# Second attention in loop turns of one batch that run into each other, and routed one-hots made eight columns at a time

## The diff under test

In the second attention one loop turn is now one batch: 128 units, `Fori(0, B - 1)` and an unrolled last batch, with the first 10 steps ahead of the loop. The steps of a turn run 8 units further, so that a turn holds the values and normalisations of the last tiles of the batch before it, and nothing is finished at a turn's end. `o_sb` becomes two tiles of half the width, stored on SyncE's queue instead of GpSimd's. The unrolled last batch leaves out the position scores of units that do not exist. In the routed stage VectorE makes both one-hots, for eight columns per instruction, and GpSimd makes none; `yg` serves as a fourth buffer for arriving weights; there are four instead of three buffers for sums; and the last outputs are stored from ScalarE's queue.

```diff
-    NT = 2 * NQ
+    NT = NG * NQ
     NU = NT * HG
-    NIT = NI // 2
+    GU = NQ * HG
+    HALF = NQ // 2
+    ROT = 2 * HG
+    SROT = 18
...
-    STEPS = range(LAG, NU + LAG)
+    def steps(last):
+        return range(ROT + LAG, NU + LAG + HG + 1 if last else NU + ROT + LAG)
...
+    SHORT = 2 * (2 * RT % NRING)
...
+    def bank_at(q):
+        n = (q - len(early)) % RT
+        return n % 2 if n < SHORT else (n - SHORT) % NRING
...
-        o_sb = m.sb("o_sb", [P, S])
+        o_sb = [m.sb(f"o_sb{s}", [P, HALF * P]) for s in range(2)]
...
-                def store_o(it, s):
-                    pool.wait_ge(o_done, it * NT + (NQ * (s + 1) + ONE))
-                    pool.sem_inc(passed)
-                    pool.dma_start(o_d[it * 2 + s, :, :], o_sb[:, :]).then_inc(o_stored, 16)
-                    pool.wait_ge(o_stored, it * 32 + 16 * (s + 1))
-                    pool.sem_inc(o_free)
...
+                def store_o(it, n):
+                    g, half = n // 2, n % 2
+                    sp.wait_ge(o_done, it * NT + (HALF * (n + 1) + ONE))
+                    sp.sem_inc(passed)
+                    sp.dma_start(o_d[it * NG + g, :, half * HALF * P:(half + 1) * HALF * P],
+                                 o_sb[half][:, :]).then_inc(o_stored[half], 16)
...
-                with pe.Fori(0, NIT) as it:
-                    for step in STEPS:
-                        x = step - LAG
-                        product(it, step)
-                        pe.wait_ge(probs_ready, it * NU + (x + 1))
-                        for item in in_step(step):
-                            into_ring(it, item)
-                        if x >= 4 and x % 4:
-                            values(it, x // 4 - 1, x % 4)
-                    for part in range(1, 4):
-                        values(it, NT - 1, part)
+                def step(it, u, last=False):
+                    x = u - LAG
+                    if u < NU or not last:
+                        product(it, u)
+                    if x >= 0:
+                        if x < NU or not last:
+                            pe.wait_ge(probs_ready, it * NU + (x + 1))
+                        for item in in_step(u, last):
+                            into_ring(it, item, last)
+                    if HG <= x and x % HG and (x < NU + HG or not last):
+                        values(it, x // HG - 1, x % HG, last)
...
+                for u in range(ROT + LAG):
+                    step(0, u)
+                with pe.Fori(0, B - 1) as it:
+                    for u in steps(False):
+                        step(it, u)
+                for u in steps(True):
+                    step(B - 1, u, True)
...
-    NG, NZ, NT = 4, 4, 3
-    NRING = 8
+    NG, NZ, NT = 4, 4, 4
+    NB = 8
+    TURNS = [c // NB for c in COLS]
...
-        w_ins = [z_sb[:, 0:KT, :], zz[:, 0:KT, :], xo[:, 0:KT, :]]
+        w_ins = [z_sb[:, 0:KT, :], zz[:, 0:KT, :], xo[:, 0:KT, :], yg[:, 0:KT, :]]
...
-                    pool.tensor_scalar(blks_hot[n % NRING][:, 0:BLOCKS[g]], iota1[:, 0:BLOCKS[g]],
-                                       blk1[:, n:n + 1], tokens[:, n // TOPK:n // TOPK + 1],
-                                       ALU.is_equal, ALU.mult).then_inc(blks_ready, 1)
...
-                    dve.tensor_scalar(rows_hot[n % NRING][:, :], iota1[:, :], row1[:, n:n + 1], None, ALU.is_equal)\
-                        .then_inc(rows_ready, 1)
+                def columns(g, n):
+                    q = TURN0[g] + n
+                    mine = slice(COL0[g] + n * NB, COL0[g] + (n + 1) * NB)
+                    N = BLOCKS[g]
+                    if q >= 2:
+                        dve.wait_ge(column_used, q - 1)
+                    dve.tensor_tensor(rows_hot[q % 2][:, :, :], wide(iota1[:, :], [P, NB, P], 1),
+                                      wide(row1[:, mine], [P, NB, P], 2), ALU.is_equal)
+                    then(dve.tensor_tensor(blks_hot[q % 2][:, :, 0:N], wide(iota1[:, 0:N], [P, NB, N], 1),
+                                           wide(blk1[:, mine], [P, NB, N], 2), ALU.is_equal))
+                    dve.tensor_tensor(blks_hot[q % 2][:, :, 0:N], blks_hot[q % 2][:, :, 0:N],
+                                      wide(of_column[:, mine], [P, NB, N], 2), ALU.mult).then_inc(rows_ready, 1)
...
-                    for c in range(COLS[0] // NE * e, COLS[0] // NE * (e + 1)):
-                        column(0, c)
+                    if 2 <= e < 2 + TURNS[0]:
+                        columns(0, e - 2)
...
+                for t in range(*GROUPS[1]):
+                    act.wait_ge(combined, t + 1)
+                    act.dma_start(out_d[t // 8, t % 8 * P:(t % 8 + 1) * P, :], xo[:, NT + t % NT, :])\
+                        .then_inc(out_stored[t % NT], 16)
```

More of the change, by code:

```diff
@@ L757, in parts, with passes @@
     def parts(u):
-        return u // (NU // 2) % 2, u // HG % NQ, u % HG, u // HG
+        return u // GU % 2, u // HG % NQ, u % HG, u // HG
+    def passes(it, g):
+        return it * (NG // 2) + g // 2
     def band(u):
@@ L788, in relative_block, with in_step @@
     NFILL = fills(NU - 1)
-    def in_step(step):
+    def in_step(step, last=False):
         x, w = step - LAG, step + ULAG
-        t = [("T", x, half) for half in range(2)]
-        up = [("U", w, c) for c in range(pieces(w)[0])]
+        t = [("T", x, half) for half in range(2)] if x < NU or not last else []
+        up = [("U", w, c) for c in range(pieces(w)[0])] if w < NU or not last else []
         return t[:1] + up[:1] + t[1:] + up[1:]
@@ L803, in again_rows, with slot, held @@
         return slice(g * DH, (g + 1) * DH)
-    STEPS = range(LAG, NU + LAG)
+    def steps(last):
+        return range(ROT + LAG, NU + LAG + HG + 1 if last else NU + ROT + LAG)
     AHEAD = LAG + ULAG
-    READ = AHEAD - RLAG
     early = [("U", w, c) for w in range(AHEAD) for c in range(pieces(w)[0])]
[L809 to L814, removed]
+    early += [item for step in range(LAG, ROT + LAG) for item in in_step(step)]
+    order = [early + [item for step in steps(last) for item in in_step(step, last)] for last in (False, True)]
+    RT = len(order[0]) - len(early)
+    SHORT = 2 * (2 * RT % NRING)
+    at = [{item: q for q, item in enumerate(items)} for items in order]
+    def bank_at(q):
+        n = (q - len(early)) % RT
+        return n % 2 if n < SHORT else (n - SHORT) % NRING
+    def slot(item, last):
+        return bank_at(at[last][item])
+    def held(item, last):
+        q = at[last][item]
+        same = [n for n in range(q) if bank_at(n) == bank_at(q)]
+        return order[last][same[-1]] if same else None
     def taker(item):
@@ L818, in taker @@
         return "dve" if n == 1 else "act"
-    taken = {item: sum(taker(i) == taker(item) for i in (early + turn)[:q + 1]) for item, q in at.items()}
-    before, total = ({who: sum(taker(i) == who for i in items) for who in ("act", "dve")}
-                     for items in (early, turn))
+    taken = [{}, {}]
+    for last in (False, True):
+        count = {"act": 0, "dve": 0}
+        for item in order[last]:
+            count[taker(item)] += 1
+            taken[last][item] = count[taker(item)]
+    total = {who: sum(taker(i) == who for i in order[0][len(early):]) for who in ("act", "dve")}
     with ExitStack() as ctx:
@@ L863, in relative_block @@
         rT_ready, o_done = m.sem("rT_ready"), m.sem("o_done")
-        o_stored, o_free = m.sem("o_stored"), m.sem("o_free")
+        o_stored = [m.sem(f"o_stored{s}") for s in range(2)]
         NC = 5
         primed = m.sem("primed")
-        from_one = slot_done + [added_done, o_done, o_free, filled] + list(left.values()) + u_stored
+        from_one = slot_done + [added_done, o_done, filled] + list(left.values()) + u_stored + o_stored
         with nc.Block() as block:
@@ L875, in _, with fill_beyond @@
                 pool.sem_inc(primed, 1)
-                def fill_beyond(it, r):
+                def fill_beyond(it, r, last):
                     if not has_beyond(r):
@@ L935, in _, with unit @@
+                def unit(it, r, last=False):
+                    fill_beyond(it, r, last)
+                    read_skewed(it, r)
+                    spread_next(it, r, last)
                 for n in range(16):
                     spread(0, 0, n // 8, n % 8)
[L937 to L947, removed]
@@ L948, in _ @@
-                for i in range(NADD):
-                    pool.wait_ge(add_loaded[i], 16 * len(range(i, NIT * NU + READ, NADD)))
+                for r in range(AHEAD):
+                    unit(0, r)
+                with pool.Fori(0, B - 1) as it:
+                    for r in range(AHEAD, NU + AHEAD):
+                        unit(it, r)
+                for r in range(AHEAD, NU):
+                    unit(B - 1, r, True)
             @block.sync
@@ L993, in _, with unit @@
                     load_part(0, 0, n)
[L994 to L1005, removed]
+                def store_o(it, n):
[4 more added lines that the diff above has]
```

(174 more changed lines are left out.)

108 lines of the change are left out of this document (53 added, 55 removed).

## What the kernel has to compute

```python
# B=4, S=1024, D=512, 16 heads of 32, float32 in and out
c = cond_attention(x, mask, idx, u_prev)          # first attention, biased by a prior
x = x + attn(c)                                   # second attention, below
x = x + ffn(adapter(x, language_ids))             # adapter, then the routed stage, below

def attn(x):                                      # per batch and head, d = 32
    Q, K, V = x@Wq.T + bq, x@Wk.T + bk, x@Wv.T + bv
    rel_pos = clip(pos[:, None] - pos[None, :] + 511, 0, 1022)
    scores = (Q@K.T + einsum('bhid,ijd->bhij', Q, rel_table[rel_pos])) / sqrt(d)
    return (softmax(scores) @ V) @ Wo.T + bo

def ffn(x):                                       # 8 experts, each token goes to its best two
    vals, ids = top_k(x @ gate_w.T, 2)
    return sum_k softmax(vals)[k] * (x @ weight[ids[k]])
```

## Baseline

| | us |
|---|---|
| median of 3 runs | 4445.35 |
| profiled execution, its own time | 4441.94 |
| its span | 4440.3 |
| TensorE matmul busy | 3851.9 (87%) |
| VectorE busy | 3033.5 (68%) |
| ScalarE busy | 2567.8 (58%) |
| GpSimd busy | 1044.4 (24%) |
| mean granted TensorE clock | 0.942 |

### Profiler output for the unedited kernel

How to read it: one execution, slowest core, us unless ns; L and a number is a source line. 1 busy time by engine, 2 the same in 40 slices (tenths; PEclk the granted TensorE clock), 3 DMA queues, 4 the chain that set the end, 5 groups by cost and what they waited for, 6 DMA issues and landing times. The chain is left out here.

```text
span 4440.3 us, 107753 instructions
## 1 busy us (share of the span) xinstructions
PE 3851.9 (87%) x33894; PEld 2896.6 (65%) x33894; DVE 3033.5 (68%) x5668; ACT 2567.8 (58%) x4644; POOL 1044.4 (24%) x1473
## 2 busy tenths in 40 slices
PE   6579799999999969996989898999889896884994
PEld 2267677787777757774666666666666664664773
DVE  9833289899899973233878787878778775775334
ACT  2422188788788862221767776777767674442331
POOL 2600000000000000002444344444444443003345
PEclk8789999999999989998999999999999998996997
DMA  2255565554554623335989999999999996433468
GB/s 73 95 181 178 157 173 133 142 152 132 144 148 128 159 91 123 120 130 159 329 290 324 292 320 299 322 294 317 303 295 331 290 323 214 138 123 115 147 218 299
DMA packets 383778, 910.75 MB, mean 205 GB/s; under 512 B 69378, under 2 KB 139778, under 8 KB 383042
## 3 DMA queue, kind: packets, MB, share of 16 engines
q1 hardware_dynamic: 311090, 603.58, 42.2%
q0 software_dynamic: 72080, 299.81, 22.1%
HBM read 509.10 MB, written 394.04 MB: 203 GB/s over the span
## 5 line engine op out<-in xcount | busy, mean ns | idle before, releaser
L1106 DVE CUSTOM_DVE_ANT_0 ab_scores<-ab_scores,ab_added 128x1024 f32<-128x1024 f32 x514 | 632.6, 1231 | 304.0 <-PE ab_scores L1175 236.2
L617 DVE CUSTOM_DVE_ANT_0 aa_scores<-aa_scores,aa_added 128x1024 f32<-128x1024 f32 x512 | 629.0, 1229 | 104.6 <-PE aa_scores L680 101.2
L584 ACT ACTIVATE aa_prob<-aa_scores,aa_negmax 128x1024 f32<-128x1024 f32 x512 | 570.6, 1115 | 144.4 <-DVE aa_negmax L617 137.3
L1155 PE MATMUL ab_bank<-ab_ident,ab_prob 128*128 128x128 f32 x4096 | 632.4, 278 | 23.1 <-DVE ab_probT L1124 15.9
L1048 ACT ACTIVATE ab_prob<-ab_scores,ab_negmax 128x1024 f32<-128x1024 f32 x514 | 572.8, 1114 | 125.7 <-DVE ab_negmax L1106 118.7
L1163 PE MATMUL ab_bank<-ab_r,ab_q 128*128 128x384 f32 (+2 forms) x1174 | 533.9, 464 | 91.9 <-ACT ab_probT L1024 24.8
L1155 PEld LDWEIGHTS ab_bank<-ab_ident,ab_prob 128*128 128x128 f32 x4096 | 509.4, 142 | 144.5 <-DVE ab_u_sb L1093 31.3
L691 PE MATMUL aa_bank<-aa_ident,aa_prob 128*128 128x128 f32 x4096 | 536.0, 274 | 0.8 <-DVE aa_probT L634 0.8
L691 PEld LDWEIGHTS aa_bank<-aa_ident,aa_prob 128*128 128x128 f32 x4096 | 482.4, 141 | 72.3 <-issue 2.2
L900 POOL DMA_DIRECT2D ab_added<-position_scores x519 | 278.2, 536 | 655.1 <-DMA position_scores<-ab_u_sb 445.9
L1024 ACT ACTIVATE ab_probT<-ab_bank 128x512 f32<-128x512 f32 x512 | 304.9, 595 | 216.7 <-PE ab_bank L1155 216.1
(11 more groups left out here) (266 smaller groups left out, 6506.6 us busy)
## 6 DMA issues: line engine op xcount, KB each, us to landing
position_scores<-ab_u_sb SPq DMA_DIRECT2D x512, 132.0 KB, 5.1
aa_added<-prior_bias SPq DMA_DIRECT2D x128, 512.0 KB, 3.5
ab_added<-position_scores POOLq DMA_DIRECT2D x128, 512.0 KB, 8.1
position_scores<-ab_u_sb SPq DMA_DIRECT2D x524, 116.0 KB, 5.7
ab_added<-position_scores POOLq DMA_DIRECT2D x128, 448.0 KB, 6.3
position_scores<-ab_u_sb SPq DMA_DIRECT2D x528, 100.0 KB, 3.8
ab_added<-position_scores POOLq DMA_DIRECT2D x131, 384.0 KB, 5.8
position_scores<-ab_u_sb SPq DMA_DIRECT2D x528, 84.0 KB, 3.6
```

Source lines behind the costliest of these rows:

```text
L584: act.activation(prob[u % NP][:, :], scores[u % 2][:, :], ACT.Exp, bias=negmax[:, u % 4:u % 4 + 1], scale=-1.0, accum_out=den[:, tt % 2, h ...
L617: dve.tensor_tensor_reduce(out=dst[:, :], in0=dst[:, :], in1=added[tt % NADD][:, :], scale=-SCALE, scalar=3e38, op0=ALU.add, op1=ALU.min, ...
L1106: dve.tensor_tensor_reduce(out=dst[:, :], in0=dst[:, :], in1=added[u % NADD][:, :], scale=-SCALE, scalar=3e38, op0=ALU.add, op1=ALU.min, a ...
L1155: last = pe.transpose(bank[slot(item)][:, j * P:(j + 1) * P], prob[n % NP][:, a:a + P], ident[:, :])
```

## A guess before measuring

TensorE bounds the second attention within a turn, and the pipeline empties at each turn's end. Second attention 85 us, routed index 9 and columns with tail 3 sum to 97 us, less about 7: 4355 us, range 4332 to 4392.

## Timing with the edit

The kernel now needs 2.5% less time.

The changed kernel takes 4336.55 us (median of 4 runs, 4333.51 to 4337.25) against 4444.61 us of the kernel before in the same comparison: a ratio of 0.9751, 95% interval 0.9735 to 0.9768.

What follows compares the result with a forecast made beforehand.

Steps and rivals of the forecast that it cites:

- About 12 us at each return, 66 us saved: Second attention: 7 drained returns to the loop's head cost 84 us; 2 left cost 18 us, so 66 us saved.
- a return that drains nothing: Second attention after the change: 9 us each, from the first attention's 7.2 us of issue plus slow clock.
- The store of the output: Second attention: TensorE's 15.9 us wait on VectorE's copy, held by GpSimd's store of `o_sb`; two halves remove some 13 us.
- The last batch: Second attention's last turn: leaving out 11 units of needless position scores saves about 6 us.
- The discount of 7 us for busy DMA engines: Taken off the summed gain: DMA engines, nearly always busy in the second attention, have fewer pauses to catch up in.
- the fear that skewed loads limit the stage: Second attention: VectorE waits for skewed loads instead; near 4440 or 4460 us; chances 0.03 within 0.3%, 0.02 slower.
- One-hots by VectorE: Routed stage: VectorE replaces GpSimd's 39.85 us of one-hots; index ready after about 30 us, 9 us sooner.
- Group 1's columns and the tail: Routed stage: group 1's columns and the tail together give about 3 us.

## Looking back

### Why the prediction was right, and which of its terms were mis-sized

The prediction named 4355 us (4332 to 4392); the time is 4336.55 us. It was right that the change pays in the attention's turns and not by less work. That the sum came so close is in part luck, as its terms missed in both directions. Against the traces' 104.7 us, the returns to the loop's head were taken 17 us too high (66 against 49). The output store was taken 7 us too low, the last batch 8 and the routed stage's blocks and end 17, and a needless discount took off 7 more. Unchanged code took 6.6 us more, for which there was no term.

- **The main cause.** The second attention's hardware loop goes back to its head 2 times instead of 7, and each such jump costs about 7 to 8 us. Shown directly: with 8 drained turns kept and two, then four of them written out per jump, 6 jumps fewer made the kernel 48.9 us faster by the ratios (43.7 us in the traces), 8.2 and 7.3 us each. Five jumps are then 37 to 41 us of the attention's 83 us.
- **"About 12 us at each return, 66 us saved" was too much.** Of the attention's 83.1 us, 49 are left for it when the output store (19.7) and the last batch (14.4) are taken off. I put the drained end and the jump together on each return. The drained end by itself shows a wait of 1.12 us where no jump follows, and the steps without values exist at drained ends with or without a jump. The other way round, I took 9 us for a return that drains nothing; one of the two has a gap of 6.90 us with units of 5.5 and 5.1 us behind it instead of about 3, the other 6.51 us with units of 7.6 and 5.0.
- **Turns that run into each other brought nothing that can be measured, once a turn is a batch.** With turns of one batch that drain at their end the kernel took 4337.52 us, ratio 0.9744 against 0.9751. The prediction had not told apart "fewer turns" from "turns that overlap"; the runs do. Where a jump followed, the two issue gaps were 10.0 us together, against 13.4 us without draining.
- **The store of the output, 13 us predicted, is 20 us.** With the output tile `o_sb` in halves on SyncE's queue and nothing else changed the kernel took 4425.17 us, ratio 0.9956. The reading was right in where the time went: TensorE's 8 waits in the middle of the turns, 15.9 us together, vanished. The other 4 us may be the slow clock behind such waits: the 20 us around the longest, from 2220 us of the trace before, had a granted clock of 0.83.
- **The last batch, 6 us predicted, is about 14 us.** Leaving out the needless position scores shortens the last nine steps by 6.1 us, as predicted. What I did not see is that the way to the next block became shorter too: from the last turned probabilities to the adapter's first product it was 40.4 us before and 32.1 us after, 8.3 us. With the output store already in halves on SyncE's queue but the needless scores still stored just ahead of it, it was 41.5 us. So those stores are the likely cause; no run leaves them out alone.
- **The attention in sum**: 19.7 + 5 x 7.3 + 14.4 = 70.6 of 83.1 us. The other 12 us I did not measure by themselves. With the five returns five drained ends fell away too; put on them, it is 2.5 us each, an estimate. At a drained end without a jump the trace shows a wait of 1.12 us and then, in steps that have no values, waits of 0.48 and 0.64 us. No run took away the draining and kept the seven jumps, and a median's interval is about 7 us to each side, so how the 12 us divide stays open.
- **The discount of 7 us for busy DMA engines was needless, and so was the fear that skewed loads limit the stage.** VectorE's waits for the loads of skewed position scores fell from 29.5 us in 34 to 21.8 us in 32, though the DMA engines had fewer pauses to catch up in.
- **One-hots by VectorE, 9 us predicted, 8.2 us measured**, from the routed stage's first product to its first turned block. The estimate from the 2.28 us subtraction was right: a batch of eight columns takes 2.2 us. The fourth buffer for arriving weights went in with it and was not tried alone; in neither trace did VectorE wait for weights there.
- **"Group 1's columns and the tail give about 3 us" missed by 17 us: it is 20.** I had passed over the fourth buffer for sums. With three of them in the changed kernel the ratio is 0.9791, 18 us slower, and its trace has 15.2 us of the 20. With three buffers VectorE waited 39.5 us for the loads of `x` that its sums need, with four 22.0 us, and as it makes the low parts of the blocks in the same order, TensorE waited 11.3 us for these instead of 3.2 us. TensorE's waits for block fetches hardly differ, 6.4 and 5.3 us, although GpSimd, which issues them, waited 24.1 us for VectorE's sums with three buffers and 2.4 us with four. The rows for both were in the trace of before:

```profile
DVE ex_xo L1969 <- DMA ex_xo<-x: 41.3, 15, 7.1
POOL ex_zz L1801 <- DVE ex_xo L1974: 22.9, 16, 4.1
```

The last outputs' store from ScalarE's queue, part of the change too, was not tried alone.

### What to carry to other kernels

When a hardware loop shows an issue gap on all engines at once, count the jumps and write out more turns per jump before building an overlap across turns: here that simple step gave 7 to 8 us per jump, and with turns of a batch the overlap on top nothing measurable. Where one engine does urgent and less urgent work in a fixed order, look for its waits in the less urgent work: one more buffer for the sums let VectorE reach the urgent low parts sooner, and the kernel was 18 us faster (15 us in the trace). And work that a loop does ahead for a turn that never comes may cost also what its stores delay at the end.

### What the runs showed of the hardware

- A jump to the loop's head took 7.3 us (traces) or 8.2 us (ratios) of the kernel's time, as the mean of six jumps taken away between bodies of 64 and of 256 units: PE's issue gap was at most 6.5 us with one turn of 64 units per jump, at most 5.2 us with two, 7.1 us with four. The Trainium skill, page "Advanced Engine Details and Errata", section "Control Flow Timing", gives about 51 ns for a branch and 108 ns for compare-and-branch; an estimate from these two figures puts 7 jumps at about 1 us. The measured gaps, 4.8 to 7.1 us each, are some fifty times longer, and the measurement decides.
- What fills the gap is not shown by a run. ScalarE, VectorE and TensorE all stand still, in the changed kernel with the DMA engines at a share of 1.03. The instruction queues carried 7 to 10 packets in 8 us across a jump and 1 or 2 in 8 us elsewhere in the turns, which makes waiting for instructions the first candidate.
- Behind a gap of 6.90 us the granted clock was 0.50 over 10 us, the 1.2 GHz level, and two score products took 1.22 us instead of 0.73. This slow stretch is part of the price of a jump.
- Leaving the loop for the written-out last batch showed no gap: the changed kernel has three loop turns, and only two issue gaps.
